# Attention and feed-forward interleaved by slots: the slots of every engine reordered, attention five slots behind at first and ahead at the end

## The diff under test

The order of the instructions is rewritten on every engine. There are 262 slots instead of 256, and a table says which heads start in which slot: head 0 starts in slot 5; ten slots (`TWICE`) hold two heads, five of them in the second batch and five at the end, so that the last head starts in slot 250. Probabilities meet the values by groups of eight heads, as before, five slots after the group's last head (four for the last group). A probability buffer is added (four instead of three). In the first batch the high piece of the intermediate is made by ScalarE instead of VectorE. Before the slots, the clearing of the key stack moves from GpSimd to ScalarE, and that of the padded values from GpSimd to VectorE; the first weight chunk is loaded from ScalarE's queue. Two chunks are in flight, as before, but loads and decoding are placed differently. In the last batch the projected attention and the residual are added first, and the feed-forward sum is added and stored in two halves. The keys of the next batch are stored and loaded one slot earlier.

Which heads start in which slot:

```diff
+LAG, LATE = 5, 3
+TWICE = (17, 21, 25, 29, 33, 241, 243, 245, 247, 249)
+SLOTS = STEPS * B + 6
+def starts():
+    return [n for n in range(LAG, STEPS * B) for _ in range(1 + (n in TWICE))][:STEPS * B]
+START = starts()
+def heads_of(n):
+    return [h for h in range(STEPS * B) if START[h] == n]
+def last_head(b):
+    return START[STEPS * b + STEPS - 1]
```

Sync queue, by slot:

```diff
+            def slot(n):
+                b, i = divmod(n, STEPS)
+                for h in heads_of(n - 1):
+                    if h % 2 == 1:
+                        transpose_pair(h // 2)
...
+                late = LATE if b == 0 else 0
+                if b + 1 < B:
+                    if i == 8 + late:
+                        store_queries(b + 1)
+                    if i == 9 + late:
+                        store_keys(b + 1)
+                    if i == 10 + late:
+                        load_queries(b + 1)
+                    if i == 11 + late:
+                        load_keys(b + 1)
...
```

GpSimd, by slot:

```diff
+            def slot(n):
+                b, i = divmod(n, STEPS)
+                for h in heads_of(n - 1):
+                    pieces_lo(h)
+                for done in range(B):
+                    if n == last_head(done) + 2:
+                        widen(done)
+                    if n == last_head(done) + (6 if done == B - 1 else 7):
+                        attention_lo(done)
+                if 0 < n <= STEPS * B:
+                    intermediate_lo(n - 1)
+                if b == 0 and i % 2 == 0 and 0 < i // 2 and i // 2 + 1 < CHUNKS:
+                    weights_lo(i // 2 + 1)
...
```

ScalarE: the exponentials, the high half of the intermediate in the first batch, the slots, and what stands before them:

```diff
+            def exponentials(h):
+                b, i = divmod(h, STEPS)
+                c = column_of(i)
+                if i == 0 and b > 1:
+                    act.wait_ge(recip_done, b - 1)
+                for t, (c0, c1) in enumerate(((0, P), (P, 3 * P))):
+                    act.wait_ge(max_done, 2 * h + t + 1)
+                    op = nc.scalar.activation(probs[:, h % 4, c0:c1], probs[:, h % 4, c0:c1], ACT.Exp, bias=nmax[:, h % 2, t:t + 1],
+                                              scale=-1.0, accum_out=rowsum[:, b % 2, t, c:c + 1])
+                op.then_inc(exp_done, 1)
...
+            def intermediate_hi(n):
+                if n > 3:
+                    act.wait_ge(down_done, n - 3)
+                act.wait_ge(inter_done, n + 1)
+                nc.scalar.activation(i_hi[:, n % 4, :], inter[:, n % 2, :], ACT.Copy).then_inc(i_hi_first, 1)
+            def slot(n):
+                b, i = divmod(n, STEPS)
+                late = LATE if b == 0 else 0
+                for done in range(B):
+                    if n == last_head(done) + 4:
+                        keep_spread(done)
+                    if n == last_head(done) + (6 if done == B - 1 else 7):
+                        attention_hi(done)
+                if b + 1 < B:
+                    if i == 2 + late:
+                        tokens_hi(b + 1)
+                    if i == 4 + late:
+                        latent_hi(b + 1)
+                    if i == 7 + late:
+                        queries_hi(b + 1)
+                    if i == 8 + late:
+                        keys_hi(b + 1)
+                    if i in (14, 15):
+                        values_hi(b + 1, i - 14)
+                if n in (3, 4):
+                    values_hi(0, n - 3)
+                heads = heads_of(n)
+                for h in heads[:1]:
+                    exponentials(h)
+                if n < STEPS * B:
+                    squares(n)
+                for h in heads[:1]:
+                    pieces_hi(h)
+                if 0 < n <= STEPS:
+                    intermediate_hi(n - 1)
+                if n < STEPS * B:
+                    tanhs(n)
+                for h in heads[1:]:
+                    exponentials(h)
+                    pieces_hi(h)
+                if b == 0 and i % 2 == 1 and i // 2 + 2 < CHUNKS:
+                    weights_hi(i // 2 + 2)
+                if n == STEPS - 2:
+                    weights_of_attention(2, 1, A_WO, A_END)
+            nc.scalar.dma_start(pk[:, 0, :], packed[:, 0, :]).then_inc(pk_loaded[0], 16)
+            nc.scalar.dma_start(sc[:, 0, :], scales[:, 0:1, :].to_broadcast([P // 16, 16, 3 * S])).then_inc(pk_loaded[0], 16)
+            act.wait_ge(zero_ready, 1)
+            for par in range(2):
+                for o in range(2):
+                    rows = slice(64 * (1 - o), 64 * (1 - o) + 64)
+                    op = nc.scalar.activation(k_stack[rows, par, o].rearrange("p g n -> p (g n)").bitcast(F32),
+                                              zero[rows, :].to_broadcast([64, H // 4 * S]), ACT.Copy)
+                op.then_inc(zeroed, 1)
             weights_of_attention(0, 2, 0, A_WK)
...
```

VectorE: the slots, and one clearing that stood on GpSimd before:

```diff
+            def slot(n):
+                b, i = divmod(n, STEPS)
+                late = LATE if b == 0 else 0
+                heads = heads_of(n)
+                c = i // 2 + 2
+                if 0 < b < B and i == 2:
+                    add_ffn(b - 1)
+                if b == 0 and i % 2 == 0 and c < CHUNKS:
+                    shifted(c)
+                    valued(c)
+                if b == 0 and i % 2 == 1 and c < CHUNKS:
+                    scaled(c)
+                for h in heads[:1]:
+                    maximum(h, 0)
+                if 0 < n <= STEPS * B:
+                    twice_gelu(n - 1)
+                for h in heads[:1]:
+                    maximum(h, 1)
+                if 0 < n <= STEPS * B:
+                    gated(n - 1)
+                for done in range(B):
+                    if n == last_head(done) + 1:
+                        reciprocals(done)
+                    if n == last_head(done) + (5 if done == B - 1 else 6):
+                        normed(done)
+                    if done < B - 1 and n == last_head(done) + 12:
+                        add_attention(done)
+                if n == last_head(B - 1) + 8:
+                    add_attention_first(B - 1)
+                if b + 1 < B:
...
+                if STEPS < n <= STEPS * B:
+                    intermediate_hi(n - 1)
+                if n < STEPS * B:
+                    polynomial(n)
+                for h in heads[1:]:
+                    maximum(h, 0)
+                    maximum(h, 1)
+            nc.vector.memset(v_pad[:, :, :, :, :, :].rearrange("p c a t h d -> p (c a t h d)").bitcast(F32), 0.0).then_inc(padded, 1)
...
```

TensorE: attention, the slots, and the start:

```diff
+            def attention_of(n):
+                for done in range(B):
+                    tail = done == B - 1
+                    if n == last_head(done) + 3:
+                        spread_sums(done)
+                    for tile in range(2):
+                        if n == START[STEPS * done + 8 * tile + 7] + (4 if tail and tile else 5):
+                            attend(2 * done + tile)
+                    for tt in range(TT):
+                        if n == last_head(done) + (7 if tail else 10 + tt):
+                            project(done, tt)
+            def slot(n):
+                b, i = divmod(n, STEPS)
+                late = LATE if b == 0 else 0
+                heads = heads_of(n)
+                for h in heads[:1]:
+                    scores(h)
+                if n < STEPS * B:
+                    gate_up(n)
+                else:
+                    attention_of(n)
+                for h in heads[1:]:
+                    scores(h)
+                if 2 <= n < STEPS * B + 2:
+                    down(n - 2)
+                if n < STEPS * B:
+                    attention_of(n)
+                if n == 2:
+                    values(0)
+                if b + 1 < B:
+                    if i == 1 + late:
+                        transpose_tokens(b + 1)
+                    if i == 3 + late:
+                        latent(b + 1)
+                    if i in (5 + late, 6 + late):
+                        queries(b + 1, i - 5 - late)
+                    if i == 7 + late:
+                        keys(b + 1)
+                    if i == 13:
+                        values(b + 1)
+            pe.wait_ge(const_ready, 1)
             transpose_tokens(0)
             pe.wait_ge(aw_ready, 1)
...
```

More of the change, by code:

```diff
@@ L40 @@
 IN_FLIGHT = 2
-TILES = 2
 KEPT = 12
@@ L234, in store_out @@
                 sp.dma_start(out_tok[b], o_sb[:, :].rearrange("p (t d) -> p t d", t=TT)).then_inc(out_stored, 16)
[L236 to L257, removed]
+            def slot(n):
[3 more added lines that the diff above has]
+                        transpose_pair(h // 2)
+                if b == 0 and i in (1, 3, 5, 7):
+                    load_chunk(i // 2 + 4)
+                if b == 0 and i == 5:
+                    load_tokens(2)
+                if b > 0 and i == 1 and b + 2 < B:
+                    load_tokens(b + 2)
+                if b < B and i == 3:
+                    load_residual(b)
+                late = LATE if b == 0 else 0
[8 more added lines that the diff above has]
+                        load_keys(b + 1)
```

(138 more changed lines are left out.)

400 lines of the change are left out of this document (141 added, 259 removed).

## The computation

```python
def reference(x, Wq, Wkv, Wk, Wv, Wo, gate_W, gate_s, up_W, up_s, down_W, down_s):
    xn = layernorm(x)
    q, lat = xn @ Wq, xn @ Wkv
    k, v = lat @ Wk, lat @ Wv                      # 16 heads of 16
    scores = where(mask, einsum('bqhd,bkhd->bhqk', q, k) * scale, min)
    att = einsum('bhqk,bkhd->bqhd', softmax(scores), v).reshape(B, S, D) @ Wo
    Wg, Wu, Wd = dequant(gate_W, gate_s), dequant(up_W, up_s), dequant(down_W, down_s)
    gate, up = xn @ Wg.T, xn @ Wu.T
    gelu = tanh(0.79788456 * (gate + 0.044715 * gate ** 3)) * gate * 0.5 + gate * 0.5
    return x + att + (gelu * up) @ Wd.T
```

## Where the time went without the edit

| what | value |
| --- | --- |
| time, median of 3 runs | 810.91 us (810.51 to 812.08) |
| time of the profiled execution | 809.92 us |
| its span | 808.1 us |
| TensorE matmul (PE) busy | 704.6 us, 87% |
| TensorE weight load (PEld) busy | 591.0 us, 73% |
| VectorE (DVE) busy | 652.9 us, 81% |
| ScalarE (ACT) busy | 594.3 us, 74% |
| GpSimd (POOL) busy | 484.8 us, 60% |
| chain of work that ended last, by engine | PE 33%, DVE 26%, ACT 18%, issue 13%, DMA 6% |

### One profiled run, no edit

The page is one execution under the profiler, slowest core; times in us unless marked ns, Lnnn a source line. Parts: engine busy times, 40 slices in busy tenths (PEclk is TensorE's granted clock), DMA queues, the critical chain, the costliest instruction groups (busy, mean ns, idle before and its releaser), DMA issues.

```text
span 808.1 us, 21542 instructions
## 1 busy us (share of the span) xinstructions
PE 704.6 (87%) x7392; PEld 591.0 (73%) x7392; DVE 652.9 (81%) x2339; ACT 594.3 (74%) x1932; POOL 484.8 (60%) x616
## 2 busy tenths in 40 slices
PE   3166569999999989999999999999999999999995
PEld 1044458878787878788787878788787878788783
DVE  4577878888888788888888788888888787888883
ACT  2245568888787778887787788777887778787872
POOL 4355675565757576565756566565656576665663
PEclk9568999999999999999999999999999999999997
DMA  3745264747759495847648485947659584857553
GB/s 123 205 108 135 67 137 87 183 100 155 121 118 160 116 169 88 187 96 168 118 110 163 113 158 98 191 94 165 125 132 148 100 171 98 185 89 159 114 92 53
DMA packets 247537, 105.07 MB, mean 130 GB/s; under 512 B 203780, under 2 KB 241156, under 8 KB 247428
## 3 DMA queue, kind: packets, MB, share of 16 engines
q1 hardware_dynamic: 247428, 103.70, 62.4%
HBM read 32.37 MB, written 20.97 MB: 66 GB/s over the span
## 4 chain that ended last, share of the span: by engine, by line
PE 33%; DVE 26%; ACT 18%; issue 13%; DMA 6%; POOL 2%; SPq 1%; DVEq 0%; ACTq 0%; POOLq 0%
PE gu L784 15%; DVE probs L657 8%; PE acc L784 7%; ACT probs L476 4%; ACT probs L474 4%; DVE inter L678 4%; PE o_ps L901 4%; DVE chain L670 4%; PE m L784 3%; PE r_ps L784 3%; DVE chain L664 2%; DMA pT<-p_pieces 2%; PE sc_ps L784 2%; ACT p_pieces L413 2%; ACT chain L493 2%
## 5 line engine op out<-in xcount | busy, mean ns | idle before, releaser
L327 POOL TENSOR_TENSOR i_lo<-inter,i_hi 128x256 f16<-128x256 f32 x256 | 172.3, 673 | 283.6 <-DVE i_hi L686 283.6
L784 PE MATMUL gu<-xT_hi,w_hi 128*128 128x256 f16 x1024 | 283.7, 277 | 29.1 <-DVE inter L678 21.9
L784 PE MATMUL gu<-xT_lo,w_hi 128*128 128x256 f16 x1024 | 282.3, 276 | 0.0
L784 PE MATMUL gu<-xT_hi,w_lo 128*128 128x256 f16 x1024 | 282.1, 276 | 0.0
L334 POOL TENSOR_TENSOR p_pieces<-probs,p_pieces 128x384 f16<-128x384 f32 x256 | 235.8, 921 | 7.1 <-ACT p_pieces L413 7.1
L657 DVE CUSTOM_DVE_ANT_0 probs<-sc_ps,mask 128x128 f32<-128x128 f32 (+1 forms) x512 | 161.8, 353 | 59.0 <-PE sc_ps L784 42.3
L493 ACT ACTIVATE chain<-chain 128x256 f32<-128x256 f32 x256 | 105.9, 414 | 75.7 <-DVE chain L664 68.8
L784 PE MATMUL acc<-w_hi,i_hi 128*128 128x256 f16 x512 | 140.9, 275 | 9.6 <-POOL i_lo L327 9.5
L474 ACT ACTIVATE probs<-probs,nmax 128x128 f32<-128x128 f32 x256 | 102.5, 400 | 62.2 <-DVE nmax L657 44.5
L784 PEld LDWEIGHTS gu<-xT_hi,w_hi 128*128 128x128 f16 x1024 | 100.7, 98 | 64.1 <-DVE inter L678 33.0
L784 PE MATMUL acc<-w_lo,i_hi 128*128 128x256 f16 x512 | 140.7, 275 | 0.0
(11 more groups left out here) (77 smaller groups left out, 998.8 us busy)
## 6 DMA issues: line engine op xcount, KB each, us to landing
q_rows<-q_pieces SPq DMA_DIRECT2D x16, 512.0 KB, 3.4
k_rows<-k_pieces SPq DMA_DIRECT2D x32, 256.0 KB, 3.1
k_stack<-k_rows SPq DMA_DIRECT2D x32, 256.0 KB, 5.2
q_stack<-q_rows SPq DMA_DIRECT2D x15, 512.0 KB, 4.7
x_in<-x SPq DMA_DIRECT2D x16, 256.0 KB, 3.6
x_res<-x SPq DMA_DIRECT2D x16, 256.0 KB, 3.3
out<-o_sb SPq DMA_DIRECT2D x16, 256.0 KB, 2.8
pk<-packed SPq DMA_DIRECT2D x8, 384.0 KB
```

The source lines that it names most:

```text
L327: nc.gpsimd.tensor_tensor(i_lo[:, i % 4, :], inter[:, i % 2, :], i_hi[:, i % 4, :], ALU.subtract).then_inc(i_split, 1)
L784: op = nc.tensor.matmul(out_, w, m, start=begin and j == 0, stop=end and j == len(terms) - 1, skip_group_check=loose)
```

## Timing with the edit

Run time went down by 4.4%.

The changed kernel takes 775.54 us (median of 4 runs, 773.99 to 776.9), the kernel before 811.48 us beside it: ratio 0.9558, 95% interval 0.9535 to 0.9581. That is 36 us less, and inside the predicted range. The profiled executions differ by 33.6 us (spans 808.1 and 774.5).

A forecast was written before the change was run, and what follows sets the result against it. TensorE was taken to set the pace in the middle and decoding to bound the first batch, with the change acting at the two ends. Sum: 811 - 33 + 5 - 14 - 6 + 2 = 765 us, 8 times in 10 between 750 and 783.

The forecast's parts named there:

- head: Start of the kernel: slot 0 starts near 20 us, not 36, and batch 1 near 86, not 119; 33 us saved.
- middle: Middle batches: TensorE sets the pace, but idles 18.3 us in all at 14 batch starts; 14 us saved.
- tail: After 790 us: projection falls inside the last slots, leaving only down, add and store; 6 us saved, 2 lost in doubled slots.
- the lag: Attention five slots behind from the start; batches 1 and 2 take over heads and an attention product, some 5 us back.
- The pause at batch starts: TensorE idle before a batch's scores, 1.33 us at 389.02, likely from the key stack; loading it a slot earlier saves 14 us.
- The copies that ScalarE now makes ahead of its exponentials: Slower case: they hold up some six slots of each batch by 0.7 us, 63 us over 15 batches, about 828 us; slower 0.03.
- running ahead: At the end, attention ahead puts the projection inside the last slots: 6 us saved, 2 lost in doubled slots.

## Looking back

### Why the prediction was right in its range, and where its terms were wrong

Forecast were 765 us, between 750 and 783; measured 775.54. The direction and the three places (head, middle, tail) were right. The sizes were not: the head was held for the largest part, and it is the middle. That the sum came within 11 us is partly luck. Between the two profiled executions the head brought 18.4 us less than forecast, the lag cost 0.9 us more and the end brought 3.1 us less, while the middle brought 10.0 us more.

The main cause: each of the twelve batches from the fourth to the fifteenth takes 43.24 us instead of 45.24, 24.0 of the 33.6 us between the two spans. TensorE has no recorded wait left between 200 and 700 us, where it had 23.6 us (14.9 before the scores at batch starts, 8.7 before gate and up products). The prediction began with the step that the middle was held by TensorE, as it was busy 45.36 of 48 us there, and that the change would act at the two ends, though it counted 14 us there too; but the other 2.64 us in 48 are what most of the gain came out of.

One piece of the new order is shown to be needed: VectorE computes the gated product, which frees TensorE's output bank, ahead of the low pieces and statistics of its slot. With that alone put back behind them, the changed kernel took 794.77 us (19.2 more). The place of the preparation matters too: with all of it but the values one slot later on every engine, the changed kernel took 786.57 us (11.0 more). That run also moved the queries, which the change had left in place, and most of its loss stands in no recorded wait. Together they aren't enough. In the kernel before, both gave 13.7 us (796.65 us), of which 11.3 are in the twelve middle batches (44.30 us each); so about half of the middle's 24.0 us is reproduced. The 1.06 us a batch that are still missing there come from some other part of the reorder, or from the queries and values that moved along. It is not the fourth probability buffer (775.68 us with three). The maxima in two parts with the exponentials started by halves, the place of ScalarE's copies, the projection in two halves, and the later place of the values and of the output's store weren't tried alone, and which of them it is stays open.

**The pause at batch starts.** The prediction read 1.33 us of idle time before the first scores of a batch as the landing of the key stack, and counted 14 us for loading it a slot earlier. The step that failed is that this wait, once gone, would leave nothing behind it. With the keys one slot earlier alone, the kernel before stayed at 810.96 us: a second wait ended at nearly the same moment. ScalarE had to wait for a pair of transposed probabilities (18.8 us between 200 and 700 us), because with the early keys the pair that leaves right behind the query and key loads lands after 7.3 us (median) where others take about 4. The middle batches even became 0.6 us longer, which hid 4.1 us won before batch 3. A third buffer for such pairs, instead of two, made the same kernel 797.66 us, 6.1 us of it won in the middle batches, so 14 us were too much for this step even with the second wait gone. The changed kernel starts the key loads 29.1 us into a batch and that pair at 32.0; the kernel before had 36.5 and 34.0, with the query load at 33.0. What is shown is that the early keys alone were not enough and that more was won in the middle once the second wait was gone too; a third buffer without early keys wasn't tried. That the spacing alone takes away the second wait in the changed kernel is read from these times and wasn't tried either.

**The waits before gate and up products.** They were no term of the sum, although the profile before has 49 of them, 21.9 us in all; 33 lie between 200 and 700 us, at most 0.3 us each and 8.7 us together. The prediction looked at the longest pauses and put these at nothing. They are the likely reason why the middle brought 24 us and not 14.

**What would have made it slower.** The copies that ScalarE now makes ahead of its exponentials were said to cost 63 us if they held up some six slots of each batch, for about 828 us. Nothing of this is seen: the middle batches are shorter and TensorE waits for nothing in them.

**The head.** 33 us were forecast, 14.6 measured. Of the forecast 33, 16 were to come from slot 0 starting at 20 us instead of 36, and it starts 13.3 us earlier (at ScalarE's first square: 27.4 instead of 40.7). The other 17 were to come from the first batch, and this is the term that was mis-sized: 83 us before and 66 after by estimate, 78.4 and 77.1 measured. Less work on VectorE was the reason given, as five slots have no maxima. But without the lag the first batch took 76.3 us, no longer than with it, and in the kernel before with the early keys alone it took 74.6 us. So the lag lets the batch start earlier and doesn't make it shorter. The clock granted to TensorE was higher in the changed kernel (0.85 instead of 0.55 between 20 and 40 us, 0.90 instead of 0.68 between 40 and 60), and still the first batch gained only 1.3 us.

The estimate speaks of VectorE alone and gives no working. Its instructions become longer beside GpSimd's. VectorE's decoding in the changed kernel (start us, us), first a chunk while GpSimd rests, then one beside its low piece:

```profile
36.77 1.03 DVE L590 TENSOR_SCALAR moved<-pk 128x768 int32<-128x768 int32 x2 [1.08 <-DMA sc<-scales]
37.90 0.96 DVE L599 TENSOR_SCALAR value<-moved 128x1536 uint16<-128x1536 uint16 x1
...
65.54 3.04 DVE L590 TENSOR_SCALAR moved<-pk 128x768 int32<-128x768 int32 x2
68.68 1.24 DVE L599 TENSOR_SCALAR value<-moved 128x1536 uint16<-128x1536 uint16 x1
...
72.08 1.75 DVE L606 SCALAR_TENSOR_TENSOR wf<-value,sc 128x1536 f32<-128x1536 f16 x1
```

GpSimd in the same stretch:

```profile
62.06 1.85 POOL L355 TENSOR_TENSOR i_lo<-inter,i_hi 128x256 f16<-128x256 f32 x1 [3.40 <-ACT i_hi L515]
63.88 3.10 POOL L332 TENSOR_TENSOR w_lo<-wf,w_hi 128x1536 f16<-128x1536 f32 x1
...
72.50 1.85 POOL L355 TENSOR_TENSOR i_lo<-inter,i_hi 128x256 f16<-128x256 f32 x1 [1.81 <-ACT i_hi L515]
74.32 3.10 POOL L332 TENSOR_TENSOR w_lo<-wf,w_hi 128x1536 f16<-128x1536 f32 x1
```

The two shifts take 1.03 us alone and 3.04 us where they start beside GpSimd's 3.10 us subtraction. GpSimd's small subtraction takes 1.85 us beside VectorE's 1.75 us scaling, and mostly 0.67 us elsewhere. A chunk leaves GpSimd every 10.44 us (63.88 to 74.32); in the kernel before two neighbouring ones were 10.93 us apart, with overlaps of its own (the scaling took 2.45 us there beside GpSimd). That the overlap sets this pace is argued from the traces and wasn't tried alone; GpSimd also stands idle for 3.40 and 1.81 us in these rows until ScalarE has made the high piece of the intermediate, so that chain is a rival. The Trainium skill, page "SBUF — State Buffer", section "SBUF: two separate sides", states that a GpSimd instruction shares one pair of ports with VectorE's instructions in a 2-port mode, or with two inputs in SBUF where GpSimd reads SBUF too, as an exclusive lock that is held for the whole instruction. The traces agree: GpSimd's subtraction at 62.06 is lengthened by 1.18 us (1.85 instead of 0.67), and VectorE's scaling ran on for 1.32 us after its start.

TensorE's first gate and up products, forecast near 20 us, start at 24.5: VectorE has the decoding of chunk 1 ahead of the low piece of the latent and waits 6.24 us for that chunk's scales:

```profile
20.34 1.03 DVE L590 TENSOR_SCALAR moved<-pk 128x768 int32<-128x768 int32 x2 [6.24 <-DMA sc<-scales]
```

**The lag's price.** 5 us were forecast for the work that batches 1 and 2 take over, and they took 5.9 us more than in the kernel before. Without the lag the changed kernel took 784.10 us, so the lag is worth 8.6 us: without it TensorE stands 16.5 us before the first key stack again and batch 1 starts 16.6 us later, but batches 1 and 2 are 8.2 us shorter. So the price is 8.2 us; the 5.9 hold what the new order saves in these batches too.

**The end.** 4 us net were forecast, 6 saved in the tail and 2 lost in slots with two heads. The tail became 8.2 us shorter and the last batch 7.3 us longer, and without running ahead the kernel took 777.90 us, 2.4 us more. The work of attention isn't saved; it is moved in front of the last slot, and only what had stood idle there is won.

### What to carry to other kernels

A wait that ends last can have another right behind it: before its length goes into a sum, look for the next wait of that slot on every engine that feeds the late one, DMA waits for a free buffer too. Put the operation that frees TensorE's output bank ahead of work that nobody waits for in that slot; in an engine's fixed order this was worth 19.2 us of the changed kernel, more than any other single place tried. In the kernel before, where another wait ended right behind it, the same move together with the early keys brought nothing (811.95 us). Add up durations of VectorE only with what GpSimd does at the same time.

### What the runs showed that I had not expected

A transposing DMA that goes out right behind larger loads from the same queue landed after 7.3 us (median of twelve in the kernel before with early keys, at most 9.1), and after 3.6 to 4.4 us in most other slots.

The clock can fall behind a pause of TensorE in the middle of the kernel. In the kernel before with early keys, after a pause of 3.13 us that ended at 296.44, the granted clock was 0.50, its 1.2 GHz level, for 3.4 us. The stretches before and in it (busy of PE, PEld, DVE, ACT, POOL; clock; DMA share; GB/s):

```profile
293.00:297.70 4.70, 1.56 (x16) 1.24 (x14) 2.15 (x9) 2.90 (x10) 2.24 (x4) 1.00 0.26 56
297.70:301.10 3.40, 3.40 (x19) 2.42 (x17) 2.75 (x11) 2.63 (x10) 2.70 (x4) 0.50 0.32 63
```

That batch took 47.0 us. A pause of 3.00 us that ended at 389.46 was followed by such a stretch too, and the batch took 47.6 us. A third one, of 3.03 us, was not, and its batch took 47.0 us all the same. So what the lower clock costs beyond the pause isn't shown here. In the middle of the kernel before, with pauses of at most 2.0 us, the clock stayed at 1.00.
